# A clip against a PSUM column, new engine orders in the convolution, and a subtraction moved to VectorE in the routing

## The diff under test

In the convolution the clip is now an elementwise minimum of `zk` with one column of PSUM (column 288 of the first bank of `v_ps`, set to 256 once), in place of a `tensor_scalar` with an immediate. As that bank is also TensorE's, the clip waits in addition for ScalarE's copy of the newest `v_ps`. ScalarE's copy of z comes after the leaky step and `zt`; VectorE adds the residual after the leaky step; TensorE does columns up ahead of columns down; GpSimd does the x steps between its two z steps and takes `x_lo` one pass earlier. The statistics of the first image are written out instead of looped. In the routing the subtraction that makes the second half of the rows moves from GpSimd to VectorE, the taking of a finished list moves into the next iteration, and the last list block starts TensorE tile by tile. In what is left out below, only counts of a semaphore of the last list block change.

```diff
--- before.py
+++ after.py
@@ -109,6 +109,7 @@
         v_ps = ps("v_ps", [P, 2, 512])
         z_ps = ps("z_ps", [P, 3, 512])
         wr_ps = ps("w_ps", [P, 2 * 512])
+        limit = v_ps[:, 0, 2 * VW:2 * VW + 1]
         w_ps, r_ps = wr_ps[:, 0:512], wr_ps[:, 512:]
         o_ps = ps("o_ps", [P, 512])
 
@@ -206,7 +207,7 @@
             for m in range(AHEAD):
                 if m < LOADS:
                     load(m, m % 2, False)
-            sp.wait_ge(s_zero, 4)
+            sp.wait_ge(s_zero, 5)
             for c in range(LOADS, max(pieces, default=0)):
                 zero_rows(c)
             fresh = max(0, min(LOADS, 2 * LPI) - AHEAD)
@@ -239,17 +240,13 @@
                 state["n"] = n
 
             def lead(k, u, stats_too):
+                s, o = u % 2, 1 - u % 2
                 g, on = gated(k, 7)
-                s, o = u % 2, 1 - u % 2
                 if on:
                     pool.wait_ge(s_zh, g + 1)
                     wait(pool, s_wmm, g - 1)
                     pool.tensor_tensor(ZD[1][:, o].rearrange("p a b -> p (a b)"), zk[:, o],
                                        ZD[0][:, o].rearrange("p a b -> p (a b)"), ALU.subtract).then_inc(s_zl, 1)
-                    pool.wait_ge(s_zl, g + 1)
-                    pool.tensor_tensor(ZC16[:, o], Z16[:, o, :, CG:CG + 1, MAIN:UP].broadcast_to([P, 2, CG, REM]),
-                                       corner_mask.rearrange("p (a c r) -> p a c r", a=1, r=REM)
-                                       .broadcast_to([P, 2, CG, REM]), ALU.mult).then_inc(s_zc, 1)
                 st = stats[:, bass.ds(state["n"] % 2, 1)]
                 if s == 0:
                     g, on = gated(k, 0)
@@ -259,6 +256,18 @@
                         pool.tensor_tensor(xc[:], ring[:, slot(g, 2), :],
                                           st[:, :, 0:1, :].rearrange("p a b w -> p (a b) w").broadcast_to([P, 2 * JG, W]),
                                           ALU.subtract).then_inc(s_xc, 1)
+                g, on = gated(k, 7)
+                if on:
+                    pool.wait_ge(s_zl, g + 1)
+                    pool.tensor_tensor(ZC16[:, o], Z16[:, o, :, CG:CG + 1, MAIN:UP].broadcast_to([P, 2, CG, REM]),
+                                       corner_mask.rearrange("p (a c r) -> p a c r", a=1, r=REM)
+                                       .broadcast_to([P, 2, CG, REM]), ALU.mult).then_inc(s_zc, 1)
+                if s == 0:
+                    g, on = gated(k, 2)
+                    if on:
+                        pool.wait_ge(s_xh, g // 2 + 1)
+                        pool.tensor_tensor(XD[1][:, 1 - u // 2], xn[:, 1 - u // 2], XD[0][:, 1 - u // 2],
+                                          ALU.subtract).then_inc(s_xl, 1)
                 else:
                     g, on = gated(k, 1)
                     if on:
@@ -268,11 +277,6 @@
                         pool.tensor_tensor(xn[:, u // 2], xc[:],
                                           st[:, :, 1:2, :].rearrange("p a b w -> p (a b) w").broadcast_to([P, 2 * JG, W]),
                                           ALU.mult).then_inc(s_xn, 1)
-                    g, on = gated(k, 3)
-                    if on:
-                        pool.wait_ge(s_xh, g // 2 + 1)
-                        pool.tensor_tensor(XD[1][:, 1 - u // 2], xn[:, 1 - u // 2], XD[0][:, 1 - u // 2],
-                                          ALU.subtract).then_inc(s_xl, 1)
 
             state = {}
             over_groups(pool, lead, boundary)
@@ -281,7 +285,7 @@
         def _(act):
             for k, t in consts.items():
                 act.dma_start(stage[:, at[k]:at[k] + shapes[k]], t).then_inc(s_const, 16)
-            act.wait_ge(s_zero, 4)
+            act.wait_ge(s_zero, 5)
             for r in (0, 32):
                 act.dma_start(b_row[r:r + 1, :], bias.rearrange("(a c) -> a c", a=1)).then_inc(s_bias, 16)
                 act.dma_start(b_col[r:r + CG, :], bias_cols).then_inc(s_bias, 16)
@@ -303,12 +307,6 @@
                     act.wait_ge(s_wmm, g + 1)
                     wait(act, s_omm, g - 1)
                     act.activation(WR[0][:, o], wr_ps[:, 0:(CG + 1) * H], ACT.Copy).then_inc(s_wh, 1)
-                g, on = gated(k, 7)
-                if on:
-                    act.wait_ge(s_clip, g + 1)
-                    wait(act, s_wmm, g - 1)
-                    wait(act, s_zc, g - 1)
-                    act.activation(ZD[0][:, o].rearrange("p a b -> p (a b)"), zk[:, o], ACT.Copy).then_inc(s_zh, 1)
                 g, on = gated(k, 6)
                 if on:
                     for n, (a, b) in enumerate(PARTS_Z):
@@ -320,6 +318,12 @@
                     act.wait_ge(s_zl, g + 1)
                     wait(act, s_wmm, g - 1)
                     act.activation(ZT16[:, s], Z16[:, s, :, 0:CG, MAIN:UP], ACT.Copy).then_inc(s_zt, 1)
+                g, on = gated(k, 7)
+                if on:
+                    act.wait_ge(s_clip, g + 1)
+                    wait(act, s_wmm, g - 1)
+                    wait(act, s_zc, g - 1)
+                    act.activation(ZD[0][:, o].rearrange("p a b -> p (a b)"), zk[:, o], ACT.Copy).then_inc(s_zh, 1)
                 if s == 0:
                     g, on = gated(k, 2)
                     if on:
@@ -332,6 +336,8 @@
         @block.vector
         def _(dve):
             dve.memset(r_ps[:, 0:H], 0.0).then_inc(s_zero, 1)
+            dve.memset(limit, CLAMP).then_inc(s_zero, 1)
+            dve.wait_ge(s_zero, 5)
             scale = {"up_rows": 2.0, "up_cols": -2.0 * 2.0 ** 0.5, "down_main_neg": -1.0, "down_tail_cols": -1.0}
             dve.wait_ge(s_const, 16 * len(shapes))
             for i, (k, n) in enumerate(shapes.items()):
@@ -401,19 +407,15 @@
                 g, on = gated(k, 7)
                 if on:
                     dve.wait_ge(s_zk, 2 * g + 2)
-                    dve.tensor_scalar(zk[:, o], zk[:, o], CLAMP, None, ALU.min).then_inc(s_clip, 1)
+                    if live(k - 5):
+                        dve.wait_ge(s_vh, k - 4)
+                    dve.tensor_tensor(zk[:, o], zk[:, o], limit.broadcast_to([P, 9 * UP]), ALU.min).then_inc(s_clip, 1)
                 g, on = gated(k, 5)
                 if on:
                     dve.wait_ge(s_vh, g + 1)
                     dve.tensor_tensor(VD[1][:, o].rearrange("p i a -> p a i"), v_ps[:, :, 0:2 * VW],
                                       VD[0][:, o].rearrange("p i a -> p a i"),
                                       ALU.subtract).then_inc(s_vl, 1)
-                g, on = gated(k, 10)
-                if on:
-                    dve.wait_ge(s_omm, g + 1)
-                    wait(dve, s_st[s], 8 * (g - s))
-                    dve.tensor_tensor(ob[:, s], o_ps[:, 0:JG * W].rearrange("p (j w) -> p j w", j=JG),
-                                      ring[:, slot(g), :], ALU.add).then_inc(s_ob, 1)
                 g, on = gated(k, 9)
                 if on:
                     dve.wait_ge(s_wh, g + 1)
@@ -429,11 +431,16 @@
                         dve.scalar_tensor_tensor(out=zk[:, s, a * 3 * UP:b * 3 * UP].rearrange("p (a b) -> p a b", b=3 * UP),
                                                  in0=z_ps[:, a:b, 0:3 * UP], scalar=-CLAMP, in1=zr[:, a:b], op0=ALU.max,
                                                  op1=ALU.min).then_inc(s_zk, 1)
+                g, on = gated(k, 10)
+                if on:
+                    dve.wait_ge(s_omm, g + 1)
+                    wait(dve, s_st[s], 8 * (g - s))
+                    dve.tensor_tensor(ob[:, s], o_ps[:, 0:JG * W].rearrange("p (j w) -> p j w", j=JG),
+                                      ring[:, slot(g), :], ALU.add).then_inc(s_ob, 1)
 
             state = {"n": -1}
-            with dve.Fori(0, G // 4) as i:
-                for u in range(4):
-                    part(0, i * 4 + u, u)
+            for k in range(G):
+                part(0, k, k % SPAN)
             over_groups(dve, lead, boundary)
 
         @block.tensor
@@ -518,13 +525,13 @@
 
             def lead(k, u, stats_too):
                 o, s = 1 - u % 2, u % 2
-                for lag, step, par in ((9, rows_down, o), (10, cols_down, s), (6, cols_up, s), (4, rows_up, u)):
+                for lag, step, par in ((9, rows_down, o), (6, cols_up, s), (10, cols_down, s), (4, rows_up, u)):
                     g, on = gated(k, lag)
                     if on:
                         step(g, par)
 
             pe.wait_ge(s_cv, 3 * len(shapes) + 6)
-            pe.wait_ge(s_zero, 4)
+            pe.wait_ge(s_zero, 5)
             over_groups(pe, lead, boundary)
 
 def conv_layouts(up, down):
@@ -719,7 +726,7 @@
         s_ba, s_xl, s_hi = sem("past_lo"), sem("x_lo"), sem("is_hi")
         s_flag, s_pass = sem("flag_set"), sem("pass")
         s_stx, s_str = [sem("xt_stored0"), sem("xt_stored1")], [sem("rows_stored0"), sem("rows_stored1")]
-        s_fin, s_fa, s_sl = sem("last_steps"), sem("last_past_lo"), sem("slots_stored")
```

(55 more changed lines are left out.)

## What the kernel has to compute

```python
def _L0_conv_ref(x, bias, up_filter, down_filter):
    y = _upfirdn2d_sep(x, up_filter, UP, 1, PADDING, float(UP * UP))
    y = y + bias[None, :, None, None]
    y = jnp.where(y >= 0, y, y * SLOPE) * GAIN
    y = jnp.clip(y, -CLAMP, CLAMP)
    y = _upfirdn2d_sep(y, down_filter, 1, DOWN, (0, 0, 0, 0), 1.0)
    return y

x = x + _L0_conv_ref(_ln_c(x), L0_conv_bias, L0_conv_up_filter, L0_conv_down_filter)
t = _to_tokens(x)
t = t + _L0_ffn_ref(_ln_t(t), ...)   # top-8 routing, silu(x w1) * (x w3), w2, weighted sum
x = _from_tokens(t, x)
```

## The kernel as it stood

| | before |
|---|---|
| median of 3 runs | 6035.41 us (6034.26 to 6037.16) |
| profiled execution | 6039.73 us, span 6038.1 us |
| TensorE matmuls busy | 5239.0 us, 87% |
| VectorE busy | 4235.6 us, 70% |
| ScalarE busy | 3910.0 us, 65% |
| GpSimd busy | 4208.3 us, 70% |
| granted TensorE clock, mean | 0.949 of full speed |

### Its profile

How to read it: one execution, slowest core, us unless ns; L and a number is a source line. 1 busy time by engine, 2 the same in 40 slices (tenths; PEclk the granted TensorE clock), 3 DMA queues, 4 the chain that set the end, 5 groups by cost and what they waited for, 6 DMA issues and landing times. The chain is left out here.

```text
span 6038.1 us, 176184 instructions
## 1 busy us (share of the span) xinstructions
PE 5239.0 (87%) x61952; PEld 3659.5 (61%) x61953; DVE 4235.6 (70%) x8435; ACT 3910.0 (65%) x6112; POOL 4208.3 (70%) x3008
## 2 busy tenths in 40 slices
PE   2999999999999999998666564999999999999974
PEld 2777777777777777777555453444444444444444
DVE  6999999999999999887998993333333333333321
ACT  2888888888888888886888784444444444444421
POOL 2999999999999999997111112676666767666631
PEclk9999999999999999999777877999999999999986
DMA  6333333333333332222333236999999999999978
GB/s 138 108 95 111 102 99 101 100 101 100 101 100 101 107 95 91 75 77 89 129 124 116 109 124 128 220 212 217 218 211 221 208 220 217 213 221 209 219 160 321
DMA packets 1130404, 891.44 MB, mean 148 GB/s; under 512 B 848946, under 2 KB 915634, under 8 KB 1130292
## 3 DMA queue, kind: packets, MB, share of 16 engines
q1 hardware_dynamic: 1006368, 574.90, 34.5%
q0 software_dynamic: 122304, 314.64, 23.7%
q10 hardware_dynamic: 1620, 0.64, 0.1%
HBM read 382.47 MB, written 440.40 MB: 136 GB/s over the span
## 5 line engine op out<-in xcount | busy, mean ns | idle before, releaser
L247 POOL TENSOR_TENSOR z<-z_leaky,z 128x1242 f16<-128x1242 f32 x512 | 1265.1, 2471 | 68.6 <-ACT z L311 68.6
L1358 POOL DMA_INDIRECT tokens<-e_y,e_scatter_ids x512 | 798.1, 1559 | 501.1 <-ACT e_y L1404 384.0
L442 PE MATMUL z_ps<-c_up_cols_hi,v_hi 128*128 128x138 f16 (+1 forms) x5120 | 941.7, 229 | 0.0
L442 PE MATMUL z_ps<-c_up_cols_lo,v_hi 128*128 128x138 f16 (+1 forms) x5120 | 928.8, 224 | 0.0
L442 PE MATMUL z_ps<-c_up_cols_hi,v_lo 128*128 128x138 f16 (+1 forms) x5120 | 928.6, 224 | 0.0
L429 DVE SCALAR_TENSOR_TENSOR z_leaky<-z_ps,z_relu 128x828 f32<-128x828 f32 (+1 forms) x1024 | 771.6, 795 | 69.0 <-ACT z_relu L317 58.1
L1459 PE MATMUL e_h_ps<-e_xt_hi,e_w_hi 128*128 128x512 f16 x2048 | 776.9, 379 | 14.7 <-DMA e_xt_lo<-e_rows 14.7
L1459 PE MATMUL e_h_ps<-e_xt_lo,e_w_hi 128*128 128x512 f16 x2048 | 776.7, 379 | 0.0
L1459 PE MATMUL e_h_ps<-e_xt_hi,e_w_lo 128*128 128x512 f16 x2048 | 776.7, 379 | 0.0
L317 ACT ACTIVATE z_relu<-z_ps 128x828 f32<-128x828 f32 (+1 forms) x1024 | 682.3, 685 | 68.1 <-PE z_ps L442 59.3
L404 DVE TENSOR_SCALAR z_leaky<-z_leaky 128x1242 f32<-128x1242 f32 x512 | 704.6, 1376 | 17.4
(11 more groups left out here) (228 smaller groups left out, 15666.2 us busy)
## 6 DMA issues: line engine op xcount, KB each, us to landing
e_w_f<-w_dram SPq DMA_DIRECT2D x192, 512.0 KB, 5.4
normed_rows<-zeros SPq DMA_DIRECT2D x132, 576.0 KB, 4.8
tokens<-zeros SPq DMA_DIRECT2D x132, 512.0 KB, 4.7
x_ring<-x_dram SPq DMA_DIRECT2D x128, 512.0 KB, 4.1
out_dram<-out_sb SPq DMA_DIRECT2D x512, 128.0 KB, 2.0
normed_rows<-r_rows SPq DMA_DIRECT2D x28, 1152.0 KB, 4.4
r_xs<-out_dram SPq DMA_DIRECT2D x31, 1024.0 KB, 5.1
tokens<-r_xt SPq DMA_DIRECT2D x28, 1024.0 KB, 6.5
```

What stands on the lines that cost most here:

```text
L247: pool.tensor_tensor(ZD[1][:, o].rearrange("p a b -> p (a b)"), zk[:, o], ZD[0][:, o].rearrange("p a b -> p (a b)"), ALU.subtract).then_in ...
L442: return pe.matmul(dst, a, b, start=first, stop=False, skip_group_check=True)
L1358: pool.indirect_dma_start(xtok, bass.IndirectOffsetOnAxis(ap=scatter_ids[:, s, t:t + 1], axis=0), yb[:, s, t], None, compute_op=ALU.add).t ...
```

## On the chip

Run time went down by 2.9%.

| | before | after |
|---|---|---|
| median | 6036.28 us (4 runs) | 5866.14 us (4 runs, 5858.13 to 5868.65) |
| ratio | | 0.9714, 95% interval 0.9698 to 0.9731 |
| profiled execution, its span | 6039.73, 6038.1 us | 5858.13, 5856.5 us |
| VectorE busy | 4235.6 us | 4162.7 us |
| GpSimd busy | 4208.3 us | 3868.8 us |

What follows compares the result with a forecast made beforehand. VectorE was taken to stay the convolution's limit and to bound the routing. Savings of 15 (convolution) + 42 (routing) + 27 (first statistics) + 5 (last list block) = 89 us gave 5945 us; range 5895 to 5990 us, faster 0.91.

Steps and rivals of the forecast that it cites:

- VectorE as the limit of the convolution: Convolution: VectorE, 96% busy beside GpSimd at 96% and TensorE at 93%, was expected to stay the limit.
- The clip's new time: Convolution: with a PSUM operand the clip shares no path with GpSimd and takes a constant time, about 1.41 us.
- The gain of a group of channels in the convolution: Convolution, 512 groups of about 5.3 us: 0.03 us less a group, 15 us in all.
- The clip's new wait for v_hi: Convolution: if 0.5 us stayed exposed in every group, 256 us, the time would be 6217 us; unlikely, slower given 0.06.
- The routing's subtraction moved from GpSimd to VectorE: Routing: subtraction takes 2.25 us on VectorE, is_hi pairs no longer held up; net 1.5 us, 28 times, 42 us.
- The first statistics: First image, ahead of the first TensorE work: writing them out saves 18.5 us of issue and 9 at loop turns, 27 us.
- the last list block: End of the routing, before the experts: overlapping the last list block saves about 5 us.

## Afterwards

### Why the prediction was wrong

The change was forecast to save 89 us (15 in the convolution, 42 by the moved subtraction, 27 in the first statistics, 5 in the last list block) and saved 170. (From 6035 us these 89 give 5946 us; 5945 was written.) The main cause of the miss is the convolution, which gained 68 us by the new orders of the engines' steps together with the new clip.

- **VectorE as the limit of the convolution: right.** It was 97% busy between 200 and 2600 us before and 98% after, while GpSimd went from 96 to 90%. With the clip alone changed, GpSimd got the same relief (its corner step, the small product into `zc`, took 0.47 us instead of 0.91), VectorE had 0.07 us more work and 0.15 us more waiting at the clip in each group, and the kernel took 6102 us against 6036. Relief of GpSimd is worth nothing here as long as VectorE's round is not shorter.
- **The clip's new time: right.** It was forecast as 1.41 us, constant, and measured as 1.42 to 1.47 us, where the old one lay anywhere between 0.74 and 2.01 us as GpSimd's steps fell. Its mean rose from 1.38 to 1.44 us.
- **The gain of a group of channels in the convolution, forecast as 0.03 us: wrong, the step that failed.** It was 0.13 us (68.4 us over 512 groups). The prediction priced the clip and gave the orders of the engines next to nothing. Taken from the starts in the timelines between 1200 and 1500 us, VectorE's steps of a group, without the turns between images, went from 5.25 to 5.13 us: the clip +0.07, the way from the statistics to the leaky step -0.08 (the relu is there in time), leaky step and residual together -0.07 (before, the clip stood 0.03 us behind the leaky step for its result, now the residual lies between), the rest -0.04. Most of what was saved is VectorE's standing between its steps, ahead of the leaky step and of the clip, which the prediction put at nothing.
- **What makes the gain is the set, not a part.** With the old clip in the new orders the convolution took 2797 us, with the new clip in the old orders 2775 us, before 2718 us, and with both 2650 us. The new orders put the clip beside GpSimd's subtraction into z, where a clip with an immediate took 1.76 us on average; the new clip has to wait for v_hi, ScalarE's copy of `v_ps`, which the old orders left exposed by 0.13 us a group (55 us in 440 groups). Each half alone costs 57 or 79 us, and the two together gain 68.
- **The orders hang together too.** With only ScalarE's copy of z put back ahead of the relu the kernel took 5985 us (+119): clip, copy, relu, leaky step and residual then form a ring of 5.4 us between two engines, neither of which is full. With only TensorE's columns down put back ahead of columns up it took 6207 us (+341), as they wait for the residual that VectorE now adds later, and columns up wait behind them. With the clip, VectorE's and ScalarE's orders changed but TensorE's and GpSimd's left, it took 6844 us, with rows up waiting for `x_lo` up to 2.6 us and the granted clock of that stretch at 0.89 instead of 0.99. VectorE's and GpSimd's orders were not put back by themselves. (Of the x steps only the subtraction of the mean lies between GpSimd's two z steps now.)
- **The clip's new wait for v_hi, named as the way to a slower kernel: real, and hidden by the orders.** It was called unlikely, at 0.5 us a group. With the clip alone it is 0.13 us a group, part of the 65 us that this kernel loses; in the changed kernel the clip waits for v_hi in 51 of the 512 groups, 37 us in all.
- **The routing's subtraction moved from GpSimd to VectorE, 42 us: right.** Alone it gave 38 us (5998 us against 6036), the subtraction taking 2.29 us on VectorE where 2.25 was reckoned.
- **The routing's other part: missed.** The taking of the finished list in a later place was given nothing. The routing fell by 65 us; with the list put back at its old place it took 15 us more, 12 of them VectorE's direct waits for TensorE's list products. The remaining 11 us go with three rows of `is_hi` that the change puts ahead of the first addition of a block (`past(0, 9)`): VectorE's waits there for ScalarE's scores fell from 17.0 to 6.2 us. That is read from the traces and was not run alone; the prediction gave it nothing either.
- **The first statistics, 27 us, and the last list block, 5 us: right in kind, too small.** Their stretches shrank by 34 and 14 us in the traces. The 64 groups' statistics took 37 us where they had taken 70, at 0.58 us a group instead of 1.09. The 27 us were all of VectorE's idle time there, 18.5 us of issue and 9.0 us that were laid to the turns of the loop. Of the 9.0, 3.4 us were the wait for x ahead of the very first statistic, and 3.1 of these stay; 1.9 us of waiting for x in the middle stay too. So the idle time fell by 22.5 us, not 27. What the forecast left out is that the statistics also overlap more closely when written out: they keep VectorE busy for 35.1 us instead of 45.4. For the list block, forecast without a working, the wait for TensorE's last list products fell from 14.5 to 6.7 us. Neither was run by itself.

The new clip is free of GpSimd because its second input is in PSUM: with the same instruction and the column in SBUF the kernel took 6282 us, and the clip up to 3.48 us. The old clip had one input in SBUF as well and was held up, so the form counts too: it took 743 ns when free, the new one never less than 1421. Hence the main cause of the 170 us: a clip that GpSimd can't hold up, within orders in which VectorE almost never waits (VectorE was 98% busy), 68 us; the routing, 65 us, of which the moved subtraction is 38, the place of the list 15 and the three earlier rows about 11; and the start and the last list block, 48 us by the traces (the profiled spans differ by 182 us, the medians by 170).

### What to carry to other kernels

When an operation and the orders around it change together, don't price the operation and wave the orders through: write down for each step which engine's step it waits for in the new order, and look for rings that are longer than the fullest engine's work (here clip, copy of z, relu, leaky step and residual, 1.47 + 1.14 + 0.88 + 1.43 + 0.47 = 5.39 us, against 5.13 us of VectorE). The clip with an immediate took 743 to 2012 ns with what GpSimd did beside it; a minimum with a column in PSUM took 1421 to 1471 ns. That is no shorter on average, so it pays only if the steadier length lets the steps around it close up. A buffer that is read later (the residual's `o_ps`) has to be written later in its producer's order as well, else everything queued behind that write waits with it.

### What the runs showed of the hardware

VectorE and GpSimd hold each other up in both directions, and not only beside an instruction that is quick when free (the clip with an immediate, 743 ns): the elementwise minimum, 1421 ns or more, does it too. With both of the clip's inputs in SBUF, x_less_mean on GpSimd took 2.49 us on average where it takes 1.28 us, and the clip up to 3.48 us. The same shows in the changed kernel in a place that nobody touched: once for each image VectorE squares the means, both inputs in SBUF, and since GpSimd's steps fall beside it now, that takes 1.32 us at the median instead of 0.48. The last one, at 2383.84 us, starts beside GpSimd's subtraction into z and ends 0.35 us after it; before, that subtraction ended as the squares began (tile view, before and then after):

```profile
L374 DVE TENSOR_TENSOR means<-parts x8: 472/481/492, 95.3 to 2462.9; 128x256 f32<-128x256 f32 x8
```

```profile
L380 DVE TENSOR_TENSOR means<-parts x8: 485/1320/1328, 62.6 to 2383.8; 128x256 f32<-128x256 f32 x8
```
